# Two recurrent layers with feed-forward blocks on eight cores: 16 steps a block in the up phase, input tiles a block ahead, two in-order queues, a norm in parts

**Profile.** The page is one execution under the profiler, slowest core; times in us unless marked ns, Lnnn a source line. Parts: engine busy times, 40 slices in busy tenths (PEclk is TensorE's granted clock), DMA queues, the critical chain, the costliest instruction groups (busy, mean ns, idle before and its releaser), DMA issues.

```text
span 3328.8 us, 39607 instructions; the slowest of 8 cores (3293.9 to 3328.8 us)
## 1 busy us (share of the span) xinstructions
PE 2890.6 (87%) x13990; PEld 1350.5 (41%) x14222; DVE 1619.2 (49%) x2818; ACT 1052.2 (32%) x1687; POOL 233.7 (7%) x301
## 2 busy tenths in 40 slices
PE   2577778795998998788888899999899989999999
PEld 0233333342444444334444444444444434444444
DVE  4843345453767765333444345656566533333333
ACT  3244444472433442333323333333333310000000
POOL 1001000000111112200000010000100010000000
PEclk9888888897999999899999999999999999999999
DMA  9256666468555554552223266444755363444432
GB/s 284 73 182 207 204 197 207 167 188 182 175 183 174 169 183 164 138 147 100 99 100 104 102 144 180 141 140 163 172 177 158 131 156 118 137 140 142 143 129 90
DMA packets 257168, 515.05 MB, mean 155 GB/s; under 512 B 21457, under 2 KB 145105, under 8 KB 248658
## 3 DMA queue, kind: packets, MB, share of 16 engines
q1 hardware_dynamic: 233010, 442.49, 40.5%
q0 software_dynamic: 23968, 70.02, 9.8%
HBM read 359.88 MB, written 184.81 MB: 164 GB/s over the span
## 4 chain that ended last, share of the span: by engine, by line
PE 61%; DMA 14%; DVE 14%; issue 5%; SPq 2%; ACT 2%; POOL 2%; another core or an unknown queue 0%; DVEq 0%; POOLq 0%; ACTq 0%
PE ps L497 11%; PE ps L1481 10%; PE ps L1283 8%; PE ps L1288 8%; PE ps L1018 7%; PE ps L1492 7%; DMA x<-xr 3%; PE ps L988 3%; PE ps L780 2%; DMA gva<-gt 2%; DVE cl L805 2%; DMA hg<-hgs 2%; SPq L380 1%; DMA sv<-gt 1%; DVE sv L795 1%
## 5 line engine op out<-in xcount | busy, mean ns | idle before, releaser
L497 PE MATMUL ps<-xnT,W1t 128*128 128x512 bf16 x2001 | 467.4, 390 | 19.3 <-DVE W1t L541 16.3
L780 PE MATMUL ps<-W2t,h1s 128*128 128x512 fp8e4 x2048 | 474.5, 392 | 0.5 <-ACT hst L658 0.5
L1481 PE MATMUL ps<-wd,hl 128*128 128x512 bf16 x1510 | 340.6, 379 | 1.4
L497 PEld LDWEIGHTS ps<-xnT,W1t 128*128 128x128 fp8e4 x2048 | 205.1, 100 | 262.2 <-issue 42.8
L780 PEld LDWEIGHTS ps<-W2t,h1s 128*128 128x128 bf16 x2048 | 206.3, 101 | 245.2 <-issue 30.0
L1368 DVE TENSOR_TENSOR hgs<-sg,ps 128x512 bf16<-128x512 bf16 x192 | 131.7, 686 | 332.2 <-PE ps L1288 204.3
L1423 ACT ACTIVATE sg<-ps 128x512 bf16<-128x512 f32 x192 | 111.7, 597 | 471.9 <-PE ps L1283 448.7
L658 ACT ACTIVATE hst<-ps,b1s 128x512 bf16<-128x512 f32 x256 | 173.7, 689 | 243.9 <-PE ps L497 243.9
L1492 PE MATMUL ps<-wo,yl 128*128 128x512 bf16 x999 | 230.1, 379 | 1.3
L1018 PE MATMUL ps<-win,uT 128*128 128x512 bf16 x1003 | 224.3, 382 | 7.3 <-ACT zst L1143 6.2
L988 PE MATMUL ps<-uT,win 128*128 128x512 bf16 x997 | 226.4, 382 | 3.6 <-ACT zst L1143 2.0
(11 more groups left out here) (190 smaller groups left out, 3435.7 us busy)
## 6 DMA issues: line engine op xcount, KB each, us to landing
h<-hst SPq DMA_DIRECT2D x128, 256.0 KB, 2.7
wst<-W2T POOLq DMA_DIRECT2D x64, 512.0 KB, 4.8
h1s<-h SPq DMA_DIRECT2D x32, 1024.0 KB, 5.7
gt<-thx SPq DMA_DIRECT2D x56, 512.0 KB, 2.7
hg<-hgs SPq DMA_DIRECT2D x48, 512.0 KB, 3.4
hl<-hg SPq DMA_DIRECT2D x32, 768.0 KB, 8.1
xt<-x SPq DMA_DIRECT2D x32, 512.0 KB, 6.8
wbp<-W1T SPq DMA_DIRECT2D x16, 1024.0 KB, 27.7
```

The source lines that it names most:

```text
L497: i = e.matmul(psum[fbank(n)][:], W1t[dc][:, ft * 128:(ft + 1) * 128], xnT[b % 2][:, dc, :], start=(dc == 0), stop=(dc == 7))
L780: e.matmul(psum[g % 4][:], H[:, f, :], W2t[f][:, hf * 512:(hf + 1) * 512], start=(f == 0), stop=False)
L1481: t = e.matmul(psum[4 + g % 4][:], hl[i][:, f, :], wd[f][:, sl], start=(f == 0), stop=(f == 23))
```

**Starting point.**

- time, median of 3: 3322.86 us
- profiled execution: 3330.35 us (span of the slowest core 3328.8 us)
- cores: 3293.9 to 3328.8 us
- TensorE busy: 2890.6 us (87%)
- VectorE busy: 1619.2 us (49%)
- ScalarE busy: 1052.2 us (32%)
- GpSimd busy: 233.7 us (7%)
- mean granted TensorE clock, slowest core: 0.958
- HBM: 164 GB/s over the span

**Computes.**

```python
x = L0_attn_x
xn = layernorm(x)
# layer 0: gates from block-diagonal 8 x (128 x 128), then a scan over time
gate_x, gate_a = sigmoid(bdl(xn, w_in, b_in)), sigmoid(bdl(xn, w_a, b_a))
a = minimum(exp(-gate_a * (softplus(a_param) + 1e-3)), 1 - 1e-5)
s = closed_form_rnn_scan(xn * gate_x * sqrt(maximum(1 - a * a, 1e-5)), a)
# ternary weights: clip(round(w / mean(abs(w))), -1, 1)
h = gelu(xn @ ternary(W1).T + b1)            # 1024 -> 4096   (up)
g = silu(h @ ternary(W2).T + b2)             # 4096 -> 1024   (down)
x = x + s * g
# layer 1: input norm, a second norm, the in-projection, a state scan, the out-projection
xn = layernorm(x)
u = layer_norm(xn)
z, xs, B, C, dt = split(u @ W_in + b_in)     # 1024 -> 4232
s = xn + (scan(dt, B, C, xs) * silu(z)) @ W_out + b_out
g = silu((silu(xn @ wg.T) * (xn @ wu.T)) @ wd.T)
return x + s * g
```

**Change tried.** The up phase gets 16 steps a block of 2 feature tiles each, with the transposes at steps 4, 5, 7, 8, 10, 11, 13 and 14 and each head's gates a step behind its transpose, all inside the block. x of block b+2 is asked for in block b (tiles 0, 1 at step 3; tiles 2, 3 at step 15), the statistics run at steps 0 and 1 and the apply at step 3; block 1's are done ahead of block 0. W2T loads are issued four tiles ahead, from the time W1 is ternary. The "below" compare of 26 of the 32 W1 tiles goes from VectorE to GpSimd, with the result in bf16. The small constants are loaded from ScalarE's queue, and VectorE's constants follow the first statistics. In the down phase x is read and the new x written on GpSimd's queue, W_in comes in 16 pieces, one in every third Q, and VectorE takes gs ahead of the recurrence of the same Q. In the in-projection each tile's norm is cut in three parts, transpose and copy, at feature tiles 7*tt + (0, 2, 4, 6, 7). The gate and up weights of the later feed-forward share one semaphore.

```diff
-    def w1_late(s):
-        return ((16, 17), (18, 19), (20, 21), (22, 23), (24, 25, 26, 27), (28, 29, 30, 31), (), ())[s]
-    FREE = 7 * 32 + 4
+    def w1_late(u):
+        return range(16 + 2 * u, 18 + 2 * u) if u < 8 else ()
+    LOW = {k: 0 if k < 10 else 1 + k % 2 for k in (3, 5, 7, 9, *range(10, 32))}
+    FREE = 7 * 32
+    TR = {4: 0, 5: 1, 7: 2, 8: 3, 10: 4, 11: 5, 13: 6, 14: 7}
+    GT = {u + 1: k for u, k in TR.items()}
...
     def sp_a(e):
-        sp_a_load(e, 0)
+        sp_a_load(e, 0, range(4))
...
+        sp_a_load(e, 1, (2, 3))
+        sp_a_load(e, 1, (0, 1))
         for b in range(NB):
-            if b + 1 < NB:
-                sp_a_load(e, b + 1)
-            for s in range(8):
...
+            for u in range(16):
+                Q = 8 * (b - 8) + u // 2
+                if b + 1 < NB and u in GT:
+                    sp_a_gates(e, b + 1, GT[u])
+                if b + 2 < NB and u == 3:
+                    sp_a_load(e, b + 2, (0, 1))
+                if b + 2 < NB and u == 15:
+                    sp_a_load(e, b + 2, (2, 3))
...
+    def pool_a_lt(e, k):
+        if k == 10:
+            e.wait_ge(dve_w1, 18)
+        elif k >= 5:
+            e.wait_ge(dve_w1, 2 * (k - 2) + 2)
+        e.tensor_scalar(low[LOW[k]][:], wbig[k], thr[:, 1:2], None, op0=ALU.is_lt).then_inc(pool_lt, 1)
+    def pool_a_w2(e, n):
+        f = n % 32
+        e.dma_start(out=wst[n % 4][:], in_=W2T[f * 128:(f + 1) * 128, :]).then_inc(d_w2[n % 4], 16)
...
+        e.wait_ge(dve_w1, 64)
+        for n in range(4):
+            pool_a_w2(e, n)
+        for b in range(1, NB):
+            if b < NB - 1:
                 pool_a_rs(e, b + 1)
             for s in range(8):
                 for n in w2_steps(b, s):
...
+                    if n + 4 < 64:
+                        e.wait_ge(dve_w2, w2_free(n))
+                        pool_a_w2(e, n + 4)
...
     def dve_a_w1(e, k):
...
+        if k not in LOW:
+            below = lt
...
+        else:
+            below = low[LOW[k]]
+            e.wait_ge(pool_lt, list(LOW).index(k) + 1)
+        e.scalar_tensor_tensor(W1t[dc][:, fg * 1024:(fg + 1) * 1024], wbig[k], thr[:, 0:1], below[:], op0=ALU.is_gt,
+                               op1=ALU.subtract, saturate=False).then_inc(dve_w1, 2 if k in LOW else 1)
...
+                if b + 1 < NB:
+                    if u == 0 and b:
+                        dve_a_stats(e, b + 1, (0, 1), 0)
+                    if u == 1 and b:
+                        dve_a_stats(e, b + 1, (2, 3), 2)
+                    if u == 3 and b:
                         dve_a_apply(e, b + 1)
...
     def sp_b(e):
         for Q in range(64):
+            sp_b_rec(e, Q)
             if Q % 2 == 1:
                 sp_b_h1(e, Q // 2 + 2)
-            sp_b_rec(e, Q)
-            sp_b_out(e, Q - 2)
-            sp_b_x(e, Q + 1)
...
     def pool_b(e):
...
-        for dc in range(8):
-            e.dma_start(out=winb[dc][:], in_=Win[dc * 128:(dc + 1) * 128, :]).then_inc(d_win, 16)
         for Q in range(66):
             pool_b_x(e, Q - 2)
+            pool_b_out(e, Q - 2)
+            if Q >= 2:
+                pool_b_load(e, Q + 1)
+            if Q % 3 == 1 and Q // 3 < 16:
+                pool_b_win(e, Q // 3)
...
     def dve_b(e):
         for Q in range(66):
+            dve_b_gs(e, Q - 2)
             if Q < 64:
                 dve_b_rec(e, Q)
-            dve_b_gs(e, Q - 2)
...
+    def at_tile(b, t, k):
+        return [(b + 1) * 4 + tt for tt in range(4) if t == 7 * tt + (0, 2, 4, 6, 7)[k] and b + 1 < NB]
+    def dve_c_next(e, b, t):
+        for part in (1, 2, 3):
+            for n in at_tile(b, t, part - 1):
+                dve_c_ln(e, n, (part,))
+        for n in at_tile(b, t, 4):
+            dve_c_xt(e, n)
```

More of the change, by code:

```diff
@@ L148, in build @@
     lt = at("lt", 192 * K, [128, 1024], F8)
-    jnk = [at(f"jnk{i}", (192 + i) * K, [128, 1024], F8) for i in range(2)]
+    low = [at(f"low{i}", o * K, [128, 1024], BF16) for i, o in enumerate((193, 64, 66))]
+    jnk = [at(f"jnk{i}", (193 + i) * K, [128, 1024], F8) for i in range(2)]
     b2a = at("b2a", 160 * K, [1, 1024], F32)
@@ L265, in w2_free, with flast @@
         return n + 1 if n < 32 else 32 + 2 * (n - 31)
-    def w1_late(s):
-        return ((16, 17), (18, 19), (20, 21), (22, 23), (24, 25, 26, 27), (28, 29, 30, 31), (), ())[s]
-    FREE = 7 * 32 + 4
+    def w1_late(u):
[4 more added lines that the diff above has]
+    GT = {u + 1: k for u, k in TR.items()}
+    GATED = {u: max((k for v, k in GT.items() if v <= u), default=-1) for u in range(16)}
     def fbank(n):
-        return n % 3 if n < FREE else (n - FREE) % 8
+        return n % 3 if n < FREE else (2, 0, 1, 3, 4, 5, 6, 7)[(n - FREE) % 8]
+    def flast(bank):
+        return max(n for n in range(240, 256) if fbank(n) == bank) + 1
     def fprev(n):
@@ L360, in gates_of, with sp_a_load @@
         return thxS[k] if b == 0 else thx[k % 2]
-    def sp_a_load(e, b):
-        for tt in range(4):
+    def sp_a_load(e, b, tts):
+        for tt in tts:
             n = b * 4 + tt
@@ new lines, in sp_a @@
+            for u in range(16):
[6 more added lines that the diff above has]
+                    sp_a_load(e, b + 2, (2, 3))
+                if u % 2 == 0:
+                    if Q == -8:
+                        e.wait_ge(pe_tr, 64)
+                        e.dma_start(out=b2a[:], in_=b2r).then_inc(d_b2, 16)
+                    if Q >= -10:
+                        sp_b_rec(e, Q)
+                    if Q == -5:
+                        e.wait_ge(dve_b2, 5)
+                        for i, r in enumerate((b2h, b2m, b2l)):
+                            e.dma_start(out=b2s[i:i + 1, :], in_=r[:]).then_inc(d_b2, 16)
+                    if Q == -4:
+                        sp_b_h1(e, 0)
+                        sp_b_h1(e, 1)
+                n = b * 32 + u * 2 + 1
+                f0 = u * 2
+                j = (n // 2) % 4
+                e.wait_ge(act_gelu, n + 1)
+                e.dma_start(out=h1_d[b * 4:(b + 1) * 4, :, f0:f0 + 2, :].rearrange("c p f t -> p c (f t)"),
+                            in_=hst[j].rearrange("p c f t -> p c (f t)")).then_inc(d_h[j], 16)
@@ L422, in pool_a @@
             e.dma_start(out=gt_d[0, k], in_=thxS[k][:]).then_inc(d_gt0, 16)
-        for b in range(NB):
-            if b + 1 < NB:
+        e.wait_ge(dve_thr, 3)
+        for k in LOW:
+            if k == 16:
+                pool_a_rs(e, 1)
+            pool_a_lt(e, k)
+        e.wait_ge(dve_w1, 64)
[3 more added lines that the diff above has]
+            if b < NB - 1:
                 pool_a_rs(e, b + 1)
@@ L451, in pe_a_gates @@
                 e.wait_ge(dve_thr, 2)
-            if gi == 1 and m == 36:
+            if gi == 1 and m == 37:
                 e.wait_ge(dve_thr, 5)
@@ L471, in pe_a @@
         for b in range(NB):
[L472 to L486, removed]
+            for u in range(16):
+                if b + 1 < NB:
+                    if u in GT:
+                        pe_a_gates(e, b + 1, GT[u])
+                    if u in TR:
+                        pe_a_trans(e, b + 1, TR[u])
+                for ft in (2 * u, 2 * u + 1):
                     n = b * 32 + ft
@@ L499, in pe_a, with dve_a_stats @@
                     i.then_inc(pe_ffn, 1)
-                if 31 in w2_steps(b, s):
-                    e.wait_ge(act_th, 2 * ((b + 1) * 8 + s - 2) + 1)
+                if u % 2 == 1 and 31 in w2_steps(b, u // 2):
+                    e.wait_ge(act_th, 2 * ((b + 1) * 8 + GATED[u]) + 2)
                     pe_a_thr(e, 1)
-    def dve_a_stats(e, b):
-        c = 17 * b
-        for tt in range(4):
+    def dve_a_stats(e, b, tts, at):
+        for j, tt in enumerate(tts, at):
             n = b * 4 + tt
@@ L560, in dve_a @@
     def dve_a(e):
-        dve_a_stats(e, 0)
+        dve_a_stats(e, 0, range(4), 0)
+        dve_const(e)
         dve_a_apply(e, 0)
@@ L574, in dve_a @@
             dve_a_w1(e, k)
-        for b in range(NB):
[L576 to L584, removed]
+            if k == 5:
+                dve_a_stats(e, 1, (2, 3), 0)
+            if k == 12:
+                dve_a_stats(e, 1, (0, 1), 2)
+        dve_a_apply(e, 1)
+        for b in range(NB):
+            for u in range(16):
+                Q = 8 * (b - 8) + u // 2
+                if b + 1 < NB:
+                    if u == 0 and b:
[3 more added lines that the diff above has]
+                    if u == 3 and b:
                         dve_a_apply(e, b + 1)
[L586 to L589, removed]
+                    if u in GT:
+                        dve_a_gates(e, b + 1, GT[u])
                 if b == 0:
-                    for k in w1_late(s):
+                    for k in w1_late(u):
                         dve_a_w1(e, k)
-                for n in w2_steps(b, s):
+                if u % 2 == 0:
+                    continue
+                for n in w2_steps(b, u // 2):
                     dve_a_w2(e, n)
@@ L633, in act_a @@
```

(88 more changed lines are left out.)

120 lines of the change are left out of this document (31 added, 89 removed).

**After the run.** New time over old: 0.929, so faster.

The changed kernel takes 3090.6 us, the median of 8 runs (3082.1 to 3095.9). Against the kernel before, run beside it, the ratio is 0.929, with a 95% interval of 0.928 to 0.931. The profiled execution took 3090.48 us, its slowest core 3088.9.

The account below looks back on a forecast made before the run. TensorE was taken as the bound, busy 2890.6 of 3328.8 us. Gains of 80 + 12 + 60 + 50 + 49 = 251 us, less about 20 given back, net 231, made 3092 us, range 3045 to 3165.

Parts of the forecast that it names:

- 80 us of waits: Up phase, 150 to 745 us: of TensorE's 89.9 us waiting for normalized x tiles, 80 us were expected to go.
- 25 us of clock: Up phase: a higher granted clock, 0.91 in one stretch before, was taken to shorten TensorE's busy time by 25 us.
- 12 for the compare on GpSimd: Start: GpSimd doing part of the W1 compare was expected to save about 12 of 16.3 us of TensorE waits.
- 20 given back: About 20 us lost again: up-phase transfers packed into less time, and one more VectorE norm ahead of block 0.
- 60 of waits: Down phase: splitting the queues and spacing W_in was expected to remove 60 of TensorE's 75.7 us waiting for gs.
- 24 of clock: Down phase: if the granted clock went from 0.93 to 0.98, TensorE's 478.86 us busy would shrink by 24.
- the first half of this loop: Down phase: residual and gate transfers alternate on one in-order queue; one gate transfer shown took 7.85 us.
- forecast 50 us: In-projection: spreading the norm was expected to remove 50 of TensorE's 66.3 us waiting for ub, leaving the entry's four tiles.
- The other side: Packed up phase hits its stores, gate and residual transfers slow to 15 us each: 3360 us; slower given 0.03.

**Why the prediction was right, and where it was not.**

The forecast was 3092 us, and the kernel takes 3090.6. That the two are so close is partly luck: the terms of the forecast missed by up to 23 us, in both directions. The main cause, as forecast: TensorE did the same work with three sets of waits removed. It waited 110.5 us for normalized x in the up phase and waits 12.3; it waited 75.7 us for gs in the down phase and waits 5.8; it waited 60.5 us for the second norm's output (ub) in the in-projection and waits 5.3. As medians of the eight cores the up phase gave 111 us, the down phase 76, the in-projection 54, and start and rest 1 each, 243 in all. The time fell by 232 us, 7%: it is the slowest core's, whose down phase took 563.2 us where the median is 549.9.

**The up phase, forecast net 97 us, measured 111.** The forecast had 80 us of waits and 25 us of clock, 12 for the compare on GpSimd and 20 given back. On the profiled core the wait for normalized x fell by 98 us, more than the 80, since the forecast counted only from 150 us on and found 89.9 there of the phase's 110.5. What removed it: x asked for at the block's start again, alone, cost 49 us; W2T loads issued in their own step again, alone, cost 38. Both were named as parts of one chain (load, statistics, power, W2T, apply), and each alone brings a stall back in every block, since VectorE takes both sorts of tile in one fixed order. The two were not undone together, so their sum says nothing; nor were the later steps of the transposes and block 1's x ahead of block 0 undone alone, and what these are worth stays open.

**The compare on GpSimd, forecast 12 us gained: wrong in its sign.** With the compare put back on VectorE the up phase was 11 us shorter on all eight cores. GpSimd takes 3026 ns for one where VectorE takes 751, and beside it VectorE's own instruction takes 1751 ns in the mean instead of 1284. TensorE's wait for ternary W1, which the forecast meant to shorten, stayed: 16.3 us before, 17.3 after, and 16.7 to 17.3 with the compare back on VectorE. The loss lies in what VectorE does behind the W1 tiles of block 0: TensorE's waits there for normalized x and for the gates are 12.3 and 11.1 us, and 8.0 and 4.8 with the compare back on VectorE. The step that failed took work off VectorE without a price for it on GpSimd or for the two running together.

**The give-back of 20 us was put on transfers and on VectorE's norm ahead of block 0.** The transfers did get slower (an h1 store lands in 4.3 us where it took 2.7), but TensorE has no wait for one in the up phase. The one give-back that the runs found is the compare's 11 us. This term and the last miss in opposite directions, 23 us too high and about 20 too low, and so hide each other in the sum.

**The down phase, forecast 84 us (60 of waits, 24 of clock), measured 76.** The size was near, the mechanism half right. The forecast had the split of the queues and the spacing of W_in take the stall apart. W_in at once, alone, cost 23 us. The residual's transfers back on the shared queue, alone, cost nothing (548.6 us against 549.9), but that is a net of two. It also took away GpSimd's waits for its own stores; with these gone and the stores alone left on GpSimd's queue the phase took 523.3 us, so that sharing one queue costs 25.3 us there. VectorE's old order, alone, cost 8 us. The two together cost 43 us, and their chain shows why: the gate load waited behind the residual's store, VectorE waited for the gate load ahead of gs, and the store waited for gs. The prediction saw the first half of this loop and left out that VectorE's new order, which the change also makes, opens it as well.

On the profiled core TensorE's named waits fell from 91.0 to 43.0 us, 48 where 60 was forecast: the wait for gs fell by 70, but 11.7 us of waiting for the scan's state (sv) are new, and the entry of the in-projection (ub and its transposed copy uT) holds 25.5 us where it held 14.8. What spacing W_in was worth in the kernel before was not measured: there VectorE waited once for a gate load (41.1 us), while W_in at once in the changed kernel stands ahead of the residual on GpSimd's queue, and GpSimd waits for a store instead (up to 60.0 us). The 43 and the 23 make 66 of the 76, if they add up; the rest has no run.

**The clock, forecast 25 us in the up phase and 24 in the down phase, measured 16 and 13.** These are the drops of TensorE's busy time on the profiled core (518.5 to 502.2 and 533.1 to 520.0 us). In the down phase the granted clock reached 0.96 and not the 0.98 of the forecast; where it reached 0.99, with the residual's loads on SyncE's queue, the busy time was 509.2, 24 below the kernel before. In the up phase it went from 0.90 to 0.97, but the low clock had lain for a large part in the waits themselves: in one stretch of 17.1 us at 0.50, TensorE was busy for 4.3.

**What held the down phase back.** On GpSimd's queue a store is followed by a wait of 306.3 us in all for it to land, ahead of the next residual add. With only the loads moved to SyncE's queue the phase was 26.6 us shorter (522.2 to 524.2 us on all eight cores), TensorE's clock in it 0.99, and the kernel took 3063.7 us, the fastest of all. So the queue that the residual was moved to had a stall of its own, which the forecast did not price.

**The in-projection, forecast 50 us, measured 54.** The norm back in the first 8 feature tiles, alone, made the phase 586.4 us (529.8 after, 583.8 before). The mechanism and the size held.

**The other side**, packed transfers that slow VectorE beyond its gain, did not come: the gate transfers took 7.7 and 9.6 us in the median where that case had 15, VectorE's waits for gates in the down phase (107.1 and 77.0 us before) are gone, and the phase after the in-projection kept its length (1356.1 and 1354.9 us).

**What to carry to other kernels.**

When the waits of a bound engine have names, their sum by phase can come close, here within 14 us of each phase, even where the cause of one is only half understood; that is no proof of the cause. Read which changes open the same loop, since undoing one of two may cost little or nothing (here -1 and 8 us alone, 43 together). And an edit that costs nothing may undo a gain and a loss at once. Price work moved to another engine at that engine's own time and at what it does to its neighbour, and not at what it frees. An engine that computes should not be the one that waits for a store to land before it issues a load: here the loads went to SyncE's queue (26.6 us less), although it carries the gates and h1 too. The stores were better left with the engine that makes the data: with them on SyncE's queue as well, the phase was back at 548.6 us.

**What was unexpected of the hardware.**

- VectorE's SCALAR_TENSOR_TENSOR with 128x1024 f32 input took 1284 ns alone and up to 2066 beside GpSimd's compare; even the apply with one tensor input took 1378 ns in the mean in that stretch where it took 808 before.
- In the down phase the granted clock followed small gaps: 0.92 before with 91 us of named waits on core 6, 0.96 after with 43, and 0.99 with 15 in the kernel with the loads on SyncE. Between the last two TensorE's busy time is 520.0 and 509.2 us (two cores, the same matmuls).
- A store of 256 KB of the residual in the down phase took, in the median from issue to landing, 3.4 us before and 3.7 in the kernel with the old order and all of it on SyncE's queue; 5.1 with loads and stores on GpSimd's queue, 6.5 with both on SyncE's, and 4.0 with the loads on SyncE's and the stores on GpSimd's. So the issuing engine alone does not set it; what does is not shown.
